# Destination rows of every fourth edge group: gathered in the histogram, kept in a table, loaded by SyncE

### What does this kernel compute?

```python
src = concat([edge_index[0], loop]); dst = concat([edge_index[1], loop])   # loop: every node to itself
h = maximum(layernorm(x), 0)
deg = segment_sum(ones_like(dst), dst, N)
dinv = where(deg > 0, rsqrt(deg), 0)
norm = dinv[src] * dinv[dst]
agg = segment_sum((h @ W)[src] * norm[:, None], dst, N) + b
x = x + where(agg >= 0, agg, prelu_a * agg)
```

### Which lines change?

Groups 4, 8, ..., 48 (12 of 50) take their destination rows by another way. GpSimd gathers them in the histogram phase, after the gathers for groups 0 to 2, into 12 buffers of their own; SyncE stores them to a table XD in DRAM. In the first phase SyncE loads the group's rows from XD into the Xd buffer, after the x1 of four groups earlier is done, and GpSimd leaves these gathers out. The gathers of Xs and Xd for group 3 move from the histogram to the first phase. VectorE waits for the load beside its other rows. The full diff:

```diff
--- before.py
+++ after.py
@@ -37,6 +37,7 @@
 HT = NT // 2
 GT = 4
 NGE = NT // GT
+NX = (NGE - 1) // 4
 SLOTS = NT * RW
 ROWS = N + SLOTS
 NF = N // 128
@@ -213,6 +214,7 @@
         self.s_scattered = m.ring("rows_scattered", 4)
         self.s_bound = m.sem("bound_gathered")
         self.s_first_idx = m.sem("first_idx")
+        self.s_own = m.ring("own_gathered", NX)
         self.gathered = [0] * 4
         self.scattered = [0] * 4
 
@@ -492,6 +494,8 @@
     psP = m.ps("prefix", [128, 512])
     s_set, s_d, s_one, s_pe, s_pre, s_sd, s_st = (sem("constants"), sem("dve"), sem("one_hot"), sem("counted"), sem("prefix"),
                                                   sem("root"), sem("rtable_stored"))
+    D = [sb(f"d{j}", [RW, GT, 128]) for j in range(NX)]
+    s_dg, s_ds = kp.s_own, sem("own_stored")
     block = m.ctx.enter_context(nc.Block())
 
     @block.gpsimd
@@ -504,17 +508,28 @@
 
         pool.affine_select(out=tri[:, :], in_=kp.ones[:, :], compare_op=ALU.is_ge, fill=0.0,
                            base=-1, pattern=[[1, 128]], channel_multiplier=-1).then_inc(s_set, 1)
-        for g in range(4):
+        for g in range(3):
             gate(kp, pool, kp.s_first_idx, g + 1)
             gather_rows(pool, kp.Xs[g], a["x"], kp.irs[g], kp.s_gathered[g])
             gather_rows(pool, kp.Xd[g], a["x"], kp.ird[g], kp.s_gathered[g])
+        for j in range(NX):
+            gather_rows(pool, D[j], a["x"], kp.dsti[:, 4 * (j + 1) * GT:(4 * (j + 1) + 1) * GT], s_dg[j])
 
     @block.sync
     def _(sp):
+        def keep(j):
+            sp.wait_ge(s_dg[j], 16 * GT)
+            sp.dma_start(slot_rows(T["XD"], j), D[j][:, :, :]).then_inc(s_ds, 16)
+
+        for j in range(NX - 2):
+            keep(j)
         sp.wait_ge(s_d, 19)
         sp.dma_start(T["R"][0:MAIN, :].rearrange("(p r) c -> p r c", p=128), RT[:, 0:NF, :]).then_inc(s_st, 16)
         sp.dma_start(T["R"][MAIN:N, :], RT[0:TAIL, NF, :]).then_inc(s_st, 16)
+        for j in range(NX - 2, NX):
+            keep(j)
         sp.wait_ge(s_st, 32)
+        sp.wait_ge(s_ds, 16 * NX)
 
     @block.vector
     def _(dve):
@@ -645,9 +660,10 @@
     e_s0, e_m, e_hd, e_ci, e_co, e_a, e_at, e_y, e_q, e_p, e_b, e_x1 = (sem("e_select"), sem("e_messages"), sem("e_self"),
         sem("e_carry_in"), sem("e_carry_out"), sem("e_summed"), sem("e_sum_out"), sem("e_product"), sem("e_parts"),
         sem("e_prelu"), sem("e_back"), sem("e_x1"))
-    e_s1 = m.ring("e_x1_stored", 2)
+    e_s1, s_own = m.ring("e_x1_stored", 2), sem("own_loaded")
 
     gathered, _ = kp.counts(3 * GT, 0)
+    kp.gathered[0] -= 16 * GT * NX
     block = m.ctx.enter_context(nc.Block())
 
     def cut(t, g):
@@ -665,6 +681,12 @@
     def rowps(b, g):
         p, n = wide_size(g)
         return b[0:p, 0:n * 128].rearrange("p (n d) -> p n d", n=n)
+
+    def complete(t, u):
+
+        if u:
+            return landed(t, u, 4, 3 * GT)
+        return landed(t, 0, 4, 2 * GT) + 16 * GT
 
     @block.sync
     def _(sp):
@@ -676,6 +698,9 @@
                         gate(kp, sp, s_s1[s], landed(t - 4, u, 4))
                         gate(kp, sp, s_x2, g - 7)
                     sp.dma_start(cut(X[s], g), wide_view(a["x"], g)).then_inc(s_x[s], 16)
+            if u == 0 and there(t, NGE) and not before(t, 4):
+                gate(kp, sp, e_x1, t - 3)
+                sp.dma_start(Xd[0][:, :, :], T["XD"].rearrange("(k p) d -> p k d", p=RW)[:, bass.ds(t - 4, GT), :]).then_inc(s_own, 16)
             if there(t, NGE):
                 r = u % 2
                 if not before(t, 2):
@@ -718,8 +743,11 @@
             gather_rows(pool, Rd[u], T["R"], irs[u], s_rows[u])
             if not before(t, 4):
                 gate(kp, pool, e_m, (t - 3) * GT)
+            if not before(t, 3):
                 gather_rows(pool, Xs[u], a["x"], irs[u], s_rows[u])
+            if u and not before(t, 4):
                 gate(kp, pool, e_x1, t - 3)
+            if u and not before(t, 3):
                 gather_rows(pool, Xd[u], a["x"], ird[u], s_rows[u])
 
         steps(pool, NGE, 1, 0, body)
@@ -728,7 +756,7 @@
     def _(dve):
         def indices(g, s):
             if there(g, NGE) and not before(g, 4):
-                dve.wait_ge(s_rows[s], landed(g - 4, s, 4, 3 * GT) + gathered[s])
+                dve.wait_ge(s_rows[s], complete(g - 4, s) + gathered[s])
                 dve.tensor_copy(irs[s][:, :], kp.srci[:, bass.ds(g * GT, GT)])
                 dve.tensor_copy(ird[s][:, :], kp.dsti[:, bass.ds(g * GT, GT)]).then_inc(e_idx, 1)
 
@@ -745,7 +773,9 @@
                     dve.wait_ge(s_x[2 * u + h], landed(t, u, 4))
                     for q in range(n):
                         dve.bn_stats(st[r][0:p, XD * h + q, :], X[2 * u + h][0:p, q, :])
-            dve.wait_ge(s_rows[u], landed(t, u, 4, 3 * GT) + gathered[u])
+            dve.wait_ge(s_rows[u], complete(t, u) + gathered[u])
+            if u == 0 and not before(t, 4):
+                dve.wait_ge(s_own, landed(t - 4, 0, 4))
             for w, x in enumerate((Xs[u], Xd[u])):
                 for q in range(GT):
                     ins = dve.bn_stats(st[r][0:RW, 2 * XD + w * GT + q, :], x[:, q, :])
@@ -2442,7 +2472,7 @@
 def gnn_kernel(nc, a, out):
     T = {name: nc.dram_tensor(f"t_{name}", shape, F32, kind="Internal").ap() for name, shape in (
         ("R", (N, 2)), ("X1", (ROWS, D)), ("X2", (ROWS, D)), ("G", (SLOTS, GW)), ("X3", (ROWS, D)),
-        ("GE", (SLOTS, D)), ("O2", (SLOTS, D)), ("dr", (NT, RW)), ("B8", (NT, SW)))}
+        ("GE", (SLOTS, D)), ("O2", (SLOTS, D)), ("dr", (NT, RW)), ("XD", (NX * GT * RW, D)), ("B8", (NT, SW)))}
     with ExitStack() as whole:
         mk = Mem(nc, whole, "k")
         kp = Keep(mk)
```

### What did one profiled run look like?

One profiled execution on the slowest core, in us unless ns is written; L12 is line 12 of the kernel. 1 busy time (PEld: TensorE's weight loads), 2 busy tenths in 40 slices (PEclk: granted clock), 3 DMA queues, 4 the chain that ended last, 5 costly groups with the idle time before them and its releaser, 6 DMA issues. The chain is left out here.

```text
span 2934.2 us, 52033 instructions
## 1 busy us (share of the span) xinstructions
PE 2190.3 (75%) x11215; PEld 1489.9 (51%) x11215; DVE 1814.1 (62%) x8347; ACT 1823.1 (62%) x4630; POOL 1440.1 (49%) x1442
## 2 busy tenths in 40 slices
PE   3376666666664777758885899666663999999996
PEld 1154444444443666648885444333332566666663
DVE  8787676766764666648886555466664544445552
ACT  0097777777774888859994333599995344444442
POOL 5177777777774666537771000000001366666663
PEclk9888888888886999988997999798997999999998
DMA  1155555555453555546662665499998111222210
GB/s 41 35 177 159 171 159 162 168 155 175 153 160 96 150 160 158 155 133 181 198 199 61 179 169 163 132 320 311 315 311 245 46 49 55 57 59 59 60 53 24
DMA packets 488297, 426.56 MB, mean 145 GB/s; under 512 B 54823, under 2 KB 384702, under 8 KB 488138
## 3 DMA queue, kind: packets, MB, share of 16 engines
q1 hardware_dynamic: 423946, 350.44, 39.7%
q0 software_dynamic: 64192, 74.09, 9.9%
HBM read 234.05 MB, written 194.13 MB: 146 GB/s over the span
## 5 line engine op out<-in xcount | busy, mean ns | idle before, releaser
L1982 POOL DMA_INDIRECT x_bx<-t_X,k_bslot x2 | 2.0, 1016 | 670.4 <-DMA t_X<-x_ve 670.1
L2235 POOL DMA_INDIRECT out_dram<-mlp_ou,mlp_iro x200 | 200.0, 1000 | 186.4 <-issue 185.8
L461 POOL DMA_INDIRECT second_xs<-t_X,second_irs x200 | 212.5, 1063 | 133.4 <-ACT second_m L1151 56.4
L461 POOL DMA_INDIRECT first_rd<-t_R,a_irs x200 | 203.4, 1017 | 119.0 <-issue 60.3
L2228 POOL DMA_INDIRECT mlp_xs<-t_X,mlp_irs x200 | 202.2, 1011 | 78.3 <-issue 59.7
L461 POOL DMA_INDIRECT a_xd<-in_x_dram,a_ird x200 | 207.9, 1040 | 65.7 <-issue 60.3
L461 POOL DMA_INDIRECT a_xs<-in_x_dram,a_irs x200 | 203.7, 1018 | 60.8 <-issue 60.5
L461 POOL DMA_INDIRECT project_xs<-t_X,project_irs x200 | 200.7, 1004 | 65.7 <-issue 62.2
L2278 DVE TENSOR_TENSOR mlp_v<-mlp_ps_r,mlp_b 126x512 f32<-126x512 f32 x50 | 34.6, 692 | 278.9 <-ACT mlp_y L2336 275.6
L2379 PE MATMUL mlp_ps_e<-mlp_h,mlp_we 128*128 128x504 f32 x400 | 188.4, 595 | 1.2 <-ACT mlp_h L2358 1.2
L2139 PE MATMUL x_ps_o<-x_ht,x_wd 128*128 128x512 f32 (+1 forms) x198 | 128.9, 738 | 80.7 <-ACT x_ht L2090 80.7
(11 more groups left out here) (391 smaller groups left out, 7036.4 us busy)
## 6 DMA issues: line engine op xcount, KB each, us to landing
t_X<-first_x SPq DMA_DIRECT2D x194, 256.0 KB, 3.1
first_x<-in_x_dram SPq DMA_DIRECT2D x97, 256.0 KB
project_x<-t_X SPq DMA_DIRECT2D x97, 256.0 KB, 3.1
x_x<-t_X SPq DMA_DIRECT2D x97, 256.0 KB, 6.3
t_X<-x_x SPq DMA_DIRECT2D x97, 256.0 KB, 6.0
out_dram<-x_ou SPq DMA_DIRECT2D x97, 256.0 KB, 6.7
t_G<-second_g SPq DMA_DIRECT2D x50, 267.8 KB
t_X<-first_xo SPq DMA_DIRECT2D x50, 252.0 KB
```

What stands on the lines that cost most here:

```text
L461: pool.indirect_dma_start(dst[:, q, :], None, table, bass.IndirectOffsetOnAxis(ap=idx[:, q:q + 1], axis=0)).then_inc(s_rows, 16)
L2235: pool.indirect_dma_start(out, bass.IndirectOffsetOnAxis(ap=iro[s][:, q:q + 1], axis=0), OU[s][:, q, :], None, bounds_check=N - 1, oob_is_ ...
```

### What were the times without the change?

| what | value |
|---|---|
| time, median of three | 2927.1 us |
| profiled execution: time / span | 2935.71 us / 2934.2 us |
| VectorE busy, whole span | 1814.1 us (62%) |
| ScalarE busy, whole span | 1823.1 us (62%) |
| TensorE busy, whole span | 2190.3 us (75%) |
| GpSimd busy, whole span | 1440.1 us (49%) |
| R row gathers, first phase: count, mean, idle before them | 200, 1017 ns, 119.0 us |
| Xs gathers, both phases: count, mean, idle before them | 200, 1018 ns, 60.8 us |
| Xd gathers, both phases: count, mean, idle before them | 200, 1040 ns, 65.7 us |
| statistics of Xs on VectorE: busy, idle before them | 43.5 us, 203.7 us |

### Faster or slower?

Change in run time: -1.4%.

The changed kernel took 2887.2 us (median of four runs, 2881.6 to 2892.9) against 2929.2 us for the kernel before: a ratio of 0.9857, 95% interval 0.9830 to 0.9884. The time forecast was 2877 us; of the 50.6 us that the sum saved, 42.0 us came. The profiled execution after has a span of 2891.4 us, 42.8 us under the one before.

A forecast was written before the change was run, and what follows sets the result against it. The prediction took GpSimd's issuing of row gathers to bound the first phase. From 2927.1 us it took 53.1 for gathers and 3.0 for waits, and added 5.5 for the histogram: 2876.5, forecast 2877 us, range 2865 to 2897.

The forecast's parts named there:

- The price of a gather in the first phase: First phase: each GpSimd gather costs 1.327 us, so 40 fewer save 53.1 us.
- 3 us of waits that would go: First phase: half of GpSimd's 6.0 us of waits for VectorE's x1 counted as saved, 3.0 us.
- GpSimd keeps the pace: First phase: four groups with 44 gathers take 14.6 us each, above VectorE's 11.4 us, so the whole saving reaches the end.
- The table loads hide: First phase: the 12 table loads go out about one group ahead on SyncE and should cost nothing.
- The fear: First phase: loads behind SyncE's store waits land 6 us late, costing 72 us, end 2948 us; chance of slower 0.04.
- The histogram's payment: Histogram: 72 gathers end near 126 us; 53 us more of gathers cost VectorE 14 one-hots, 5.5 us.

### Why was the prediction right, and where its sum was off?

The forecast, 2877 us with 2865 to 2897, held the 2887.2 us measured. The kernel became faster because GpSimd's issuing of row gathers set the pace of the first phase, and the change takes 40 gathers out of it, into a stretch of the histogram in which GpSimd idled: from first to last gather's start the phase went from 758.6 to 703.4 us, 55.2 us less. With the first phase changed and no gathers or stores for the table in the histogram the kernel took 2870.3 us, 60 us under the 2930.3 us of the kernel before, timed beside it; in its trace 56.3 us of that lie in the first phase and 3.4 us in its earlier start. The range also held an error that the prediction did not foresee: the histogram's cost came not from a slower VectorE but from slower gathers, and that the forecast still fits is owed to the width of the range, not to insight.

- **The price of a gather in the first phase.** The prediction divided the phase's gather time by its gathers, 1.327 us each, and added 3 us of waits that would go: 56.1 us in all. (The phase's time by its own terms, 758.6 us between starts and 1.3 us for the last gather, is 759.9 us and not the 759.7 us that it wrote; the price stays 1.327 us.) Measured: 55.2 us with the whole change, 56.3 us with the first phase's part alone, and GpSimd's waits for VectorE's x1 went from 6.0 to 3.3 us. Right.
- **GpSimd keeps the pace.** Four groups of 44 gathers were to leave VectorE still waiting. Between 400 and 600 us it waits 45.6 us for gathered rows, ten times, where it waited 56.2 us, twelve times. Right: the other engines had room, so every gather removed came out at the end.
- **The table loads hide.** The fear was that SyncE sends them too late. No wait for one appears in the trace. Right.
- **The histogram's payment: this term was mis-sized.** The prediction took from the profile before that gathers go out 1.32 us apart beside one-hots and that VectorE pays, so that 72 gathers end near 126 us and VectorE's part is 5.5 us longer. In the changed kernel's trace it was the other way round. VectorE made 77 one-hots in 30 us beside the gathers, as many as without, and finished the table R 3.2 us earlier than before; but the 46 gathers between 40.9 and 112 us took 12.3 us more than at 1.00 us each (44 of them 1.27 us, the first and the last 1.2 us). The last gather ended at 137.6 us instead of 126 us, and with its store it held the phase's end. The first phase began at 144.6 us instead of 132.0 us: 12.6 us, not 5.5 us. With sixteen of the 72 gathers left out and all twelve stores kept the first phase began at 130.8 us and the kernel took 2878.2 us, so it was the gathers. With the gathers and stores added to the histogram and the first phase of before the kernel took 11.7 us more than before (7.6 to 15.8 us by the interval), some 3 us of which belong, as an estimate from its trace, to that kernel's own order of stores (R's store waits there behind the last gathered rows).
- **The sum again.** -55.2 + 12.6 = -42.6 us, against -42.8 us between the two spans and -42.0 us between the medians. Of the 8.6 us that the prediction's sum had too much, 7.1 us are the histogram's term. The two parts of the change alone add up to -59.9 + 11.7 = -48.2 us, which lies inside the interval of the whole change (-34 to -50 us) but is a looser check. What happens behind the first phase's last gather moved by little: the next phase's first gather came 45.8 us earlier (874.0 for 919.8 us), and 3.0 us of that were given back later, which no run here traces to a cause.

In one execution VectorE is slowed and in the other GpSimd, as if the two excluded each other for part of an instruction. In the trace before, the one-hot in flight at a gather's end took 0.45 us instead of 0.31 us; in the trace after, each gather took 1.27 us and started in step with a one-hot, 1.58 us apart, four pairs of one-hots each. For GpSimd's first 24 gathers both kernels ask the same of the two engines, but the traces had already parted at 41 us, at the eighth, long before the first store of the table at 75 us. With one-hots by tensor_tensor both effects were gone (gathers of 1.05 us, one-hots of one length, VectorE as busy), so neither the stores nor a busy VectorE as such makes gathers take 1.27 us.

The Trainium skill has a rule for such pairs in "SBUF — State Buffer", section "Who interferes with whom": "Issue order, not op shape, decides who blocks". By the same section tensor_scalar in a two-port mode and GpSimd lock each other out for a whole instruction, and tensor_tensor has no such mode, though with both inputs in SBUF it contends with GpSimd's reads. The traces agree that either engine can be the one that yields, with the 0.45 us and the 1.27 us above. They do not show a lock for a whole instruction: one-hots of 0.31 us run unstretched within a gather of 1.01 us. That the lock is on the port, and that these one-hots run in that mode, no run here shows.

Open: what picks the order. The one profile of the kernel before shows VectorE yielding; all four profiles of kernels with the table's buffers and these one-hots show GpSimd yielding, even the one that never gathers into those buffers. So it may be chance between executions or something in the changed programs, and no run here separates the two. Which order the unprofiled runs took, and so how much of their spread (2881.6 to 2892.9 us) comes from it, is open too.

### What carries over to other kernels?

Where one engine's issuing sets the pace of a phase, the price of its instructions is the phase's time over their count, and moving some into a phase where that engine idles pays in full as long as the engine next in line still waits. The room in the other phase has to be counted with the duration that the instruction has there, beside what runs there, at its worst: a row in which the other engine was the one that yielded shows only half of the bargain. Here the histogram held 56 gathers without starting the next phase later than before (130.8 us for 132.0 us; with 24 gathers and no stores it was 128.6 us); the last sixteen cost 9.1 us by the times and 13.8 us by the traces, of the 21 us (16 x 1.33 us) that they saved in the first phase.

### What did the hardware show that was not expected?

A GpSimd gather beside VectorE's f16 one-hots by tensor_scalar fell into one of two rhythms, which held as long as gathers and one-hots ran together: gathers of 1.01 us and one stretched one-hot per gather (seen in the one trace of the kernel before), or gathers of 1.27 us and none stretched (seen in the changed kernel and in the three other kernels that kept these one-hots and had the table's buffers). The first 24 gathers and the one-hots beside them are the same in all of these kernels; what decides between the rhythms is not shown. After the one-hots ended, near 112 us, gathers of the changed kernel went back to 1.00 us at once.
